# Router logits with tokens on partitions, a one-comparison choice, and each batch placed behind its own choice

## The edit

The logits are computed one tile at a time with the tile as weights, so that nodes come out on partitions, and the bias is added by a third matmul with a row of ones. The copy by ScalarE and the turning go. The choice is one comparison with the maximum. The row carries an offset for each pick, and the picks are counted; if the count is not N (a tie), the general path runs. Rows of a batch are computed right behind its own choice, and the choice now stands ahead of the next batch's layer-norm scale on VectorE. (The general path, and constants, change accordingly; left out here.)

```diff
-                def logits(b, i):
-                    pe.wait_ge(s_xTk, b * UNITS + ceil_div((i + 1) * HB, 2 * P))
-                    ...
-                    for k in range(KD):
-                        last = pe_.matmul(l_ps[0:NE, i, 0:HB], rwT[:, k, :], xT[:, b % 2, k, i * HB:(i + 1) * HB],
-                                          start=(k == 0), stop=(k == KD - 1))
-                def turn_logits(b):
-                    ...
+                def logits(b):
+                    if b >= 2:
+                        pe.wait_ge(s_oh, b - 1)
                     for j in range(LB):
-                        last = pe_.transpose(lt_ps[:, j * NE:(j + 1) * NE], lT[:, b % 2, j * P:(j + 1) * P],
-                                             ident[0:NE, 0:NE])
+                        if j % 2 == 0:
+                            pe.wait_ge(s_xTk, b * UNITS + j // 2 + 1)
+                        to = l_ps[:, b % 2, j * NE:(j + 1) * NE]
+                        for k in range(KD):
+                            pe_.matmul(to, xT[:, b % 2, k, j * P:(j + 1) * P], rwT[:, k, :], start=(k == 0),
+                                       stop=False, skip_group_check=True)
+                        last = pe_.matmul(to, one32[:], rbR[:], start=False, stop=True, skip_group_check=True)
+                    last.then_inc(s_l, 1)
...
-                    logits(b, 0)
-                    logits(b, 1)
-                    turn_logits(b)
-                    if b >= 1:
-                        ranks(b - 1)
-                ranks(NB - 1)
+                    logits(b)
+                    ranks(b)
                 extra_slots()
...
-                def keep_logits(b):
-                    ...
-                    act_.activation(lT[:, b % 2, :].rearrange("p (i n) -> p i n", i=2), l_ps[0:NE, 0:2, 0:HB],
-                                    ACT.Identity, bias=rbT[:]).then_inc(s_lk, 1)
...
-                    link(dve.tensor_tensor(is_max[:], lg, lmax[:].unsqueeze(2).broadcast_to([P, LB, NE]),
-                                           ALU.is_ge))
-                def choose(b):
-                    down = down32[:].unsqueeze(1).broadcast_to([P, LB, NE])
-                    link(dve.tensor_tensor(is_max[:], is_max[:], down, ALU.mult))
-                    link(dve.tensor_reduce(lfirst[:], is_max[:], AX.X, ALU.max))
-                    hits = dve.tensor_tensor(onehot[:, b * LB:(b + 1) * LB, :], down,
-                                             lfirst[:].unsqueeze(2).broadcast_to([P, LB, NE]), ALU.is_equal)
+                    hits = dve.tensor_tensor(onehot[:, b * LB:(b + 1) * LB, :], lg,
+                                             lmax[:].unsqueeze(2).broadcast_to([P, LB, NE]), ALU.is_ge)
...
                 for b in range(NB):
                     if b + 1 < NB:
                         residual(b + 1)
+                    choose(b)
                     if b + 1 < NB:
                         rstd_of(b + 1)
-                    choose_start(b)
-                    choose(b)
-                    if b >= 1:
-                        place(b - 1)
-                weights_fit()
-                place(NB - 1)
+                    else:
+                        weights_fit()
+                    place(b)
                 extra_slots()
```

More of the change, by code:

```diff
@@ L138, in gnn_moe_kernel @@
         rwT = sb("rwT", [P, KD, NE], F32)
-        rbT = sb("rbT", [NE, 1], F32)
+        rbR = sb("rbR", [1, NE], F32)
         esum = sb("esum", [P, 9], F32)
@@ L419, in _ @@
                     (bet[:], beta.rearrange("(k p) -> p k", p=P)),
-                    (rbT[:], rb.rearrange("(e a) -> e a", a=1)),
+                    (rbR[:], rb.rearrange("(a e) -> a e", a=1)),
                     (rwT[:, 0, :], rw[:, 0:P].rearrange("e p -> p e")),
@@ L739, in gnn_moe_kernel @@
         b1r = sb("b1r", [2, NE + 1, EH], F16, experts)
-        down32 = sb("down32", [P, NE], F32, experts)
+        one32 = sb("one32", [1, P], F32, experts)
         valid = sb("valid", [P, NE], F16, experts)
@@ L822, in _ @@
                 for to, pattern, base, mult in (
-                    (down32[:], [[-1, NE]], NE, 0),
                     (limits[:], [[P, 2]], P, 0),
@@ L838, in _ @@
                 pool_.memset(one_row[:], XS2 * W1S / B1S).then_inc(s_rc, 1)
-                pool_.memset(nowhere[:], 0.0).then_inc(s_rc, 1)
+                pool_.memset(nowhere[:], -float(NE * STRIDE * P)).then_inc(s_rc, 1)
+                pool_.memset(one32[:], 1.0).then_inc(s_rc, 1)
                 pool.wait_ge(s_rc, 12)
@@ L1165, in gnn_moe_kernel @@
             xT = sb("xT", [P, 2, KD, BN_], F32, ctx)
-            lT = sb("lT", [NE, 2, BN_], F32, ctx)
             lmax = sb("lmax", [P, LB], F32, ctx)
-            lfirst = sb("lfirst", [P, LB], F32, ctx)
-            is_max = sb("is_max", [P, LB, NE], F32, ctx)
             picked = sb("picked", [P, LB, NE], F32, ctx)
@@ L1173, in gnn_moe_kernel @@
             ediag = sb("ediag", [NE, NE], F16, ctx)
+            ediag32 = sb("ediag32", [NE, NE], F32, ctx)
             extra_page = sb("extra_page", [1, EXTRA], I32, ctx)
@@ L1177, in gnn_moe_kernel @@
             fits = sb("fits", [P, 1], F32, ctx)
-            unfit = sb("unfit", [1, 2], F32, ctx)
+            unfit = sb("unfit", [1, 3], F32, ctx)
+            taken = sb("taken", [NE, 1], F32, ctx)
             rowf = sb("rowf", [P, T], F32, ctx)
@@ L1182, in gnn_moe_kernel @@
             l_ps = psum("l_ps", [P, 4, 512], F32, ctx)
-            lt_ps = l_ps[:, 2, :]
             m_ps = l_ps[:, 3, :]
@@ L1225, in gnn_moe_kernel @@
             s_l = sem("logits_done", ctx)
-            s_lk = sem("logits_kept", ctx)
-            s_lT = sem("logits_turned", ctx)
             s_oh = sem("onehot_ready", ctx)
@@ L1330, in turn_x @@
                     last.then_inc(s_xT, 1)
-                def logits(b, i):
-                    pe.wait_ge(s_xTk, b * UNITS + ceil_div((i + 1) * HB, 2 * P))
-                    if b >= 1:
-                        pe.wait_ge(s_lk, b)
-                    for k in range(KD):
-                        last = pe_.matmul(l_ps[0:NE, i, 0:HB], rwT[:, k, :], xT[:, b % 2, k, i * HB:(i + 1) * HB],
-                                          start=(k == 0), stop=(k == KD - 1))
-                    if i == 1:
-                        last.then_inc(s_l, 1)
-                def turn_logits(b):
-                    pe.wait_ge(s_lk, b + 1)
-                    if b >= 1:
-                        pe.wait_ge(s_oh, b)
-                    for j in range(LB):
-                        last = pe_.transpose(lt_ps[:, j * NE:(j + 1) * NE], lT[:, b % 2, j * P:(j + 1) * P],
-                                             ident[0:NE, 0:NE])
-                    last.then_inc(s_lT, 1)
+                def logits(b):
+                    if b >= 2:
+                        pe.wait_ge(s_oh, b - 1)
+                    for j in range(LB):
+                        if j % 2 == 0:
[6 more added lines that the diff above has]
+                    last.then_inc(s_l, 1)
                 def ranks(b):
@@ L1379, in extra_slots @@
                     last.then_inc(s_count, 1)
-                    pe.wait_ge(s_over, 1)
+                    pe.wait_ge(s_over, 2)
+                    pe_.matmul(slots_ps[:, 2 * EXTRA + 3:2 * EXTRA + 4], ones_e[:, 0:1], taken[:], start=True, stop=True,
+                               skip_group_check=True)
                     pe_.matmul(order_ps, upper32[:], over[:, 0:1], start=True, stop=True,
@@ L1509, in keep_x @@
                                         ACT.Copy).then_inc(s_xTk, 1)
-                def keep_logits(b):
-                    act.wait_ge(s_l, b + 1)
-                    if b >= 2:
-                        act.wait_ge(s_lT, b - 1)
-                    act_.activation(lT[:, b % 2, :].rearrange("p (i n) -> p i n", i=2), l_ps[0:NE, 0:2, 0:HB],
-                                    ACT.Identity, bias=rbT[:]).then_inc(s_lk, 1)
                 apply_bn(0)
@@ L1528, in _ @@
                         root(b + 1)
-                    keep_logits(b)
                     if b + 1 < NB:
@@ L1622, in rstd_of, with choose @@
                                              op0=ALU.mult, op1=ALU.mult).then_inc(s_r2, 1)
-                def choose_start(b):
-                    vec.wait_ge(s_lT, b + 1)
-                    lg = lt_ps[:, 0:LB * NE].rearrange("p (t e) -> p t e", e=NE)
+                def choose(b):
+                    vec.wait_ge(s_l, b + 1)
+                    lg = l_ps[:, b % 2, 0:LB * NE].rearrange("p (t e) -> p t e", e=NE)
                     link(dve.tensor_reduce(lmax[:], lg, AX.X, ALU.max))
-                    link(dve.tensor_tensor(is_max[:], lg, lmax[:].unsqueeze(2).broadcast_to([P, LB, NE]),
-                                           ALU.is_ge))
-                def choose(b):
-                    down = down32[:].unsqueeze(1).broadcast_to([P, LB, NE])
-                    link(dve.tensor_tensor(is_max[:], is_max[:], down, ALU.mult))
```

(34 more changed lines are left out.)

## The computation

```python
x = x + gnn(layernorm(x), src, dst, ...)         # segment sums, two-layer MLP, batch norm
xf = layernorm(x)
logits = xf @ router_w.T + router_b              # [3125, 32]
idx = argmax(logits, axis=-1)                    # one expert for each node
h = relu(einsum('nd,ndh->nh', xf, W1[idx]) + b1[idx])
x = x + relu(einsum('nh,nhd->nd', h, W2[idx]) + b2[idx])
```

## Baseline

| | before |
|---|---|
| time, median of 3 runs | 460.26 us (454.74 to 465.63) |
| profiled execution: its own time / its span | 455.27 us / 453.6 us |
| mean granted TensorE clock, share of full speed | 0.938 |
| busy: PE, DVE, ACT, POOL | 356.4, 308.8, 245.5, 98.9 us |
| span from 330.0 to 343.5 us: PE, DVE, ACT, POOL busy | 10.34, 11.47, 11.61, 0.00 us |
| span from 343.5 to 381.0 us: PE, DVE, ACT, POOL busy | 30.27, 20.59, 10.94, 25.30 us |
| span from 394.0 to 453.6 us: PE, DVE, ACT, POOL busy | 36.75, 37.00, 30.74, 38.05 us |

### Its profile

The page is one execution under the profiler, slowest core; times in us unless marked ns, Lnnn a source line. Parts: engine busy times, 40 slices in busy tenths (PEclk is TensorE's granted clock), DMA queues, the critical chain, the costliest instruction groups (busy, mean ns, idle before and its releaser), DMA issues. The chain is left out here.

```text
span 453.6 us, 8279 instructions
## 1 busy us (share of the span) xinstructions
PE 356.4 (79%) x2649; PEld 229.6 (51%) x2649; DVE 308.8 (68%) x707; ACT 245.5 (54%) x458; POOL 98.9 (22%) x116
## 2 busy tenths in 40 slices
PE   0015895999999999999985999994677868999820
PEld 0004563666666666666542555552445443777610
DVE  4799898767676767585103899996589551688830
ACT  1145784656556565565203987861687500888710
POOL 6750062000000000000002000001004664177770
PEclk9999997999999999999996999999599888999965
DMA  6999930000000000000007123000001223456410
GB/s 214 281 155 283 271 84 1 0 2 0 1 0 1 0 1 0 1 1 0 0 1 199 41 48 90 7 2 2 2 1 58 83 91 117 135 152 179 132 50 6
DMA packets 34126, 30.60 MB, mean 67 GB/s; under 512 B 12212, under 2 KB 30833, under 8 KB 34080
## 3 DMA queue, kind: packets, MB, share of 16 engines
q1 hardware_dynamic: 30516, 21.94, 19.1%
q0 software_dynamic: 3568, 8.13, 5.4%
HBM read 14.98 MB, written 16.66 MB: 70 GB/s over the span
## 5 line engine op out<-in xcount | busy, mean ns | idle before, releaser
L282 PE MATMUL h_ps<-at,xhl 128*128 (+1 forms) x800 | 150.8, 339 | 0.1
L321 ACT ACTIVATE at<-build_ps 128x500 f32 (+1 forms) x160 | 103.8, 730 | 64.3 <-PE build_ps L275 63.8
L282 PEld LDWEIGHTS h_ps<-at,xhl 128*128 (+1 forms) x800 | 76.1, 99 | 49.8 <-issue 3.6
L245 DVE TENSOR_TENSOR zoh<-iota,z 128x1008 f16<-128x1008 f16 x80 | 56.7, 709 | 46.2 <-PE build_ps L275 45.7
L275 PE MATMUL build_ps<-zoh,soh 128*128 128x126 f16 x640 | 54.3, 232 | 13.0 <-DVE soh L245 11.6
L275 PEld LDWEIGHTS build_ps<-zoh,soh 128*128 128x128 f16 x640 | 45.6, 104 | 25.7 <-DVE soh L245 11.5
L245 DVE TENSOR_TENSOR soh<-iota,slo 128x1024 f16<-128x1024 f16 x80 | 57.2, 715 | 0.0
L1301 POOL DMA_INDIRECT out_dram<-yT,hT x36 | 38.1, 1057 | 24.5 <-DVE yT L1721 16.3
L888 PE MATMUL up_ps<-hs,w1s 128*128 128x400 f16 x192 | 35.5, 345 | 6.9 <-DVE hs L965 6.9
L816 POOL MEMSET esum<- 128x9 f32 x1 | 0.1, 107 | 166.0 <-issue 166.0
L1290 POOL DMA_INDIRECT by_expert<-xt,row x25 | 25.3, 1012 | 40.1 <-DVE row L1654 33.7
(11 more groups left out here) (221 smaller groups left out, 534.4 us busy)
## 6 DMA issues: line engine op xcount, KB each, us to landing
by_expert<-nobody SPq DMA_DIRECT2D x2, 4144.0 KB, 25.8
hT<-by_expert SPq DMA_DIRECT2D x16, 259.0 KB, 3.6
xt<-in_x_dram SPq DMA_DIRECT2D x4, 640.0 KB, 5.0
xs<-in_L_ffn_W_dram SPq DMA_DIRECT2D x4, 512.0 KB
w<-in_L_gnn_W_dram SPq DMA_DIRECT2D x2, 512.0 KB, 7.4
out_dram<-yT,hT POOLq DMA_INDIRECT x36, 2.6
hT<-by_expert SPq DMA_DIRECT2D x4, 129.5 KB
xt<-in_x_dram SPq DMA_DIRECT2D x1, 512.0 KB
```

The lines of the kernel that those rows point to most:

```text
L245: dve.tensor_tensor(to[:, u].rearrange("p b (i two) -> p b i two", two=2), iota16[:, 0:n].rearrange("p (i two) -> p i two", two=2).unsquee ...
L282: last = pe_.matmul(self.h_ps[:, g % 2, k, 0:GN], xhl[:, bass.ds(t, 1), part, k * P:(k + 1) * P].rearrange("p a b -> p (a b)"), self.at[:, ...
L321: act_.activation(to.rearrange("p t (b r) -> p b t r", r=W), fr.rearrange("p b (t r) -> p b t r", r=W), ACT.Copy).then_inc(self.s_at, 1)
```

## On the chip

Run time went up by 2.9%.

| | before | after |
|---|---|---|
| time, median (all executions of the comparison) | 459.83 us (454.74 to 465.63, 4) | 467.71 us (466.04 to 472.96, 4) |
| ratio after to before, 95% interval | | 1.0289 (1.0224 to 1.0355) |
| profiled execution: its own time / its span | 455.27 / 453.6 us | 472.96 / 471.1 us |
| mean granted TensorE clock | 0.938 | 0.898 |
| first turning of the block to first turning of a page | 317.71 to 385.91: 68.2 us | 318.29 to 402.65: 84.4 us |

The kernel became 2.9% slower. Ratios leave out executions that were disturbed on the chip, medians and ranges do not. The profiled execution of the kernel after is the longest of its four.

The account below looks back on a forecast made before the run. GpSimd's 25 scatters were taken to set the stage's end. A first scatter some 8 us sooner, less 2 us for longer rounds, ended scatters about 5 us earlier; 4 to 5 us counted gave 455.5 us, within 448 to 461 us.

Parts of the forecast that it names:

- The 15 small matmuls of a batch: On TensorE, a batch's logits with tiles as weights: taken at 2 to 3 us, near the 2.34 us of before.
- The one case of the prediction in which the kernel ends slower: Small matmuls at twice the cost, 5 us a batch: rounds of 11 us, last rows at 378 us, time about 468 us.
- The first scatter: On GpSimd: placing each batch behind its own choice brings it forward by about one batch, some 8 us.
- Rounds: From batch to batch: 8.4 us instead of 7.9, as the next scale stands behind the choice; costs 2 us over four rounds.
- The last scatter: On GpSimd, without backlog behind the last rows: scatters end near 376 us, about 5 us earlier; 4 to 5 us counted.
- The unused matmuls: On TensorE, 30 matmuls starting only behind the last rows: can hold the first page, so 4 to 5 us is counted.
- The page stage: Behind the scatters, starting when all have landed: itself unchanged.

## Review

### Why the prediction was wrong

The main cause: the logits' matmuls with a tile as weights cost 5.4 to 7.8 us of TensorE a batch instead of 2.3 to 2.6 (33.6 us instead of 12.1 over five batches), and they stand on the path of every round. With the old logits put back alone, all else of the change kept, the kernel took 455.0 us, 1.0001 (0.9970 to 1.0032) of the kernel before; with the whole change the ratio was 1.0289.

- The 15 small matmuls of a batch were taken at 2 to 3 us, near the 2.34 us of the old ones. This step failed, and it decides the sign: they took 5.4 to 7.8 us. The 2.34 us were 8 matmuls of 320 columns behind 8 small weight loads of 32 columns; the new form has 30 loads of 128 columns, each for a matmul of 32 columns. It streams fewer columns (960 instead of 2560) and takes longer, so the number of loads with their matmuls, rather than the columns streamed, sets its time; no run separates a load from its matmul. At 0.15 us a pair of the two (a tile of six in 0.90 us) a batch is 4.5 us at the full clock; at 0.26 us it is 7.8 us at the half.
- The one case of the prediction in which the kernel ends slower was small matmuls at twice the cost, 5 us a batch, and 468 us. Its mechanism is what came, and 467.7 us was measured, but that the numbers are so close is partly luck: a batch took 6.7 us on average, and the last rows came at 389.3 us of the profiled execution instead of 378; what follows them was taken at 90 us and took 82 (to the end of the span at 471.1 us).
- The clock was not in the sum. Before, from the first logits to the last rows, the granted clock was 0.95; after, 0.59, in a stretch in which TensorE was busy 96% of the time. TensorE worked without a break from 368.5 to 388.0 us, and the clock stayed at half; in other unbroken work it fell to half, as at 344.2 us, two tiles into a batch's logits. All four executions of the kernel after have a mean clock of 0.898 to 0.908 over the whole span, the ten with the old logits in the new order 0.932 to 0.955. With about 22 us for five batches at the full clock (0.90 us a tile), about 11 us of the 33.6 are an estimate of what the half clock cost in the logits; the number of loads with their matmuls accounts for the other 10 us over the 12.1 of before. No run with the new logits held the clock at full throughout, so this split stays an estimate.
- The first scatter was to come about 8 us sooner, as each batch is placed behind its own choice. Right in its place: counted from the first tile that TensorE turns in this block, 7.2 us with the old logits in the new order, 3.7 us with the new ones, which take the rest.
- Rounds were to grow from 7.9 to 8.4 us: 2.4 us of logits, 6.0 us of choice, scale and normalising in line with them. The second part was sized well: 5.1 to 5.9 us were measured from a choice to the next batch's logits. Only the logits made the rounds 11.5 to 13.6 us. With the old logits in the new order they were 9.2 us, of which 1.4 us is the copy and turning that the change drops.
- The last scatter was to end about 5 us sooner, of which 4 to 5 us remain at the end. No run showed it. In the new order with the old logits the last rows came 2.7 us later than before (54.5 against 51.8 us from the block's first turning); GpSimd then had no backlog, as forecast, so the last scatter was issued 1.4 us earlier. The page began no earlier: its loads started 3.5 us behind the last scatter instead of 2.3, and the 44 unused matmuls ended only 0.25 us before the first page was turned. With the old logits the new choice and placing bring nothing that can be measured; with logits of 2.4 us and no copy or turning, as forecast, they were not run.
- The unused matmuls were named as something that can hold the first page. They did, for about 1 us with the whole change.
- The page stage was to stay as it is. Right: 56.6 and 56.2 us.

Dropping 8 of the 30 loads and their matmuls (one bias matmul for a batch) cut the five batches' logits to 20.9 us and the ratio to 1.0088 (1.0022 to 1.0154). With the scale ahead of the choice again the ratio was 1.0231 (1.0141 to 1.0320), so the new order is not the main cost.

### What to carry to other kernels

Swapping which operand of a matmul is the weights changes the number of weight loads; count the loads and take their price from a row with the same type and columns, not from the matmul row that is replaced. A constant added by a matmul of one row costs a full load each time, so put it into one matmul for many tiles. And an earlier start on one engine is worth nothing until each later wait (the rounds' cadence, the loads, unused matmuls in the queue) has been followed to the end.

### What the runs showed of the hardware

- A busy TensorE can be at its half clock. The kernel after has it busy in 57.8 of 60.1 us at a mean granted clock of 0.59, with weight loads in 51.0 us; the kernel before, busy 31.1 of 40.5 us, had 0.95. In the kernel after the clock stayed at 0.50 through 19.5 us without a break (368.5 to 388.0 us), and at about 357.7 us it fell though TensorE had not stopped since 342.0. Idle gaps are what sends the clock back in the Trainium skill, "TensorE: Matmul & The Clock Gate", section "HAM oscillation — how this bites in real kernels"; here it fell without a gap, and the measurement decides.
- Weight loads went from 47% to 85% of the stretch, matmuls from 77% to 96%. The Trainium skill, "Perfetto Trace Analysis", section "Identifying the Most-Contended Engine", takes the share of weight loads, and not that of matmuls, as a measure for TensorE; here both rose, so this trace does not tell which is the better one.
- One wide matmul behind each tile did not hold the clock: two batches had 1.00, one 0.50, two lay between. What decides it was not found.
